# Experts: the order in which VectorE splits rows and weights, and what each layer waits for

## The edit

VectorE does the second half of the rows (c = 1) before weight pieces 6 and 7, where before it did them after. TensorE's hidden layer waits for the first four pieces of its expert's weights, and its second layer for all eight; before, the hidden layer waited for all eight.

```diff
@@ tensor, body
                     n = 2 * i + par
-                    pe.wait_ge(w_split, PIECES * (n + 1))
+                    pe.wait_ge(w_split, PIECES * n + PIECES // 2)
                     pe.wait_ge(gT_done, DC * n + DC)
...
                     scatter_last_of_previous(n)
+                    pe.wait_ge(w_split, PIECES * (n + 1))
                     pe.wait_ge(h_split, FC * n + FC + 2)
@@ vector, body
                         if more or par == 0:
+                            if t == 3:
+                                rows(n + 1, 1)
                             weights(n + 1, 1 - par, range(2 * t, 2 * t + 2))
-                            if t >= 2:
-                                rows(n + 1, t - 2)
+                            if t == 2:
+                                rows(n + 1, 0)
```

## What the kernel has to compute

```python
x = hidden_states.reshape(-1, d)                 # d = 256
tok = top_idx.T                                  # 8 experts x 512 tokens
gathered = x[tok]
h = gelu(einsum('ecd,edf->ecf', gathered, W1) + b1[:, None, :])      # f = 1024
out_e = einsum('ecf,efd->ecd', h, W2) + b2[:, None, :]
weighted = (out_e * w[..., None]).reshape(-1, d)
out = zeros_like(x).at[tok.reshape(-1)].add(weighted)
```

## The kernel as it stood

| | |
|---|---|
| time, median of 3 runs | 1468.22 us (1467.8 to 1468.3) |
| the profiled execution's own time | 1465.05 us |
| its span in the trace | 1463.3 us |
| TensorE busy | 1366.2 us (93%) |
| VectorE busy | 1022.6 us (70%) |
| ScalarE busy | 849.6 us (58%) |
| L1889, second layer, three forms | 73.8 + 72.5 + 72.4 us |
| TensorE waiting in L1879 for L1966 and for L1972, experts from 1220 us on | 4.8 us and 1.9 us |

### One profiled run, no edit

How to read it: one execution, slowest core, us unless ns; L and a number is a source line. 1 busy time by engine, 2 the same in 40 slices (tenths; PEclk the granted TensorE clock), 3 DMA queues, 4 the chain that set the end, 5 groups by cost and what they waited for, 6 DMA issues and landing times. The chain is left out here.

```text
span 1463.3 us, 39165 instructions
## 1 busy us (share of the span) xinstructions
PE 1366.2 (93%) x16495; PEld 847.5 (58%) x16495; DVE 1022.6 (70%) x1808; ACT 849.6 (58%) x1146; POOL 350.6 (24%) x494
## 2 busy tenths in 40 slices
PE   4999999999999999999999999998888659999998
PEld 2445555555555555555555554354655349898987
DVE  5677777777777777777777897365664346776765
ACT  2337777776777776777776778832556333323331
POOL 5213333101133101133201000440444243232200
PEclk8999999999999999999999999999999869999999
DMA  8845655533356523355433220286200073222200
GB/s 291 272 158 184 210 168 189 164 95 113 124 166 196 166 86 125 107 187 186 158 101 99 70 82 19 78 273 219 92 11 24 29 241 103 80 73 72 72 1 29
DMA packets 83452, 186.96 MB, mean 128 GB/s; under 512 B 10232, under 2 KB 39256, under 8 KB 81240
## 3 DMA queue, kind: packets, MB, share of 16 engines
q1 hardware_dynamic: 70040, 141.48, 29.1%
q10 hardware_dynamic: 10368, 37.75, 8.0%
q0 software_dynamic: 2880, 5.38, 1.5%
HBM read 136.31 MB, written 47.71 MB: 126 GB/s over the span
## 5 line engine op out<-in xcount | busy, mean ns | idle before, releaser
L783 DVE TENSOR_REDUCE max_parts<-ring 128x1 f32<-128x512 f32 x1024 | 642.9, 686 | 192.9 <-PE ring L551 192.2
L710 ACT ACTIVATE prob<-score 128x1024 f32<-128x1024 f32 x512 | 521.0, 1025 | 104.3 <-PE score L597 104.2
L610 PE MATMUL low<-prob,val 128*17 128x256 f32 x4096 | 320.4, 385 | 0.3 <-ACT head_out L704 0.2
L551 PE MATMUL ring<-stack,qs 64*128 64x512 f32 x1024 | 274.0, 494 | 9.7 <-DMA stack<-mask_rows 8.6
L551 PEld LDWEIGHTS ring<-stack,qs 64*128 64x128 f32 x1024 | 111.5, 183 | 220.8 <-issue 118.8
L597 PEld LDWEIGHTS score<-qs,stack 64*128 64x128 f32 x2048 | 213.8, 185 | 27.4 <-ACT prob L710 15.2
L597 PE MATMUL score<-qs,stack 64*128 64x256 f32 x2048 | 225.7, 282 | 0.0
L335 POOL CAST k_part<-k_full 128x256 fp32r<-128x256 f32 x134 | 53.4, 398 | 351.3 <-ACT k_full L676 307.5
L512 PE MATMUL ring<-ctxr,weights 128*32 128x256 f32 x1792 | 117.4, 379 | 0.0
L610 PEld LDWEIGHTS low<-prob,val 128*17 128x17 f32 x4096 | 68.0, 95 | 70.5 <-ACT prob L710 0.6
L337 POOL TENSOR_TENSOR k_part<-k_full,k_part 128x256 fp32r<-128x256 f32 x134 | 98.4, 734 | 10.8
(11 more groups left out here) (224 smaller groups left out, 1856.8 us busy)
## 6 DMA issues: line engine op xcount, KB each, us to landing
stack<-k_parts SPq DMA_DIRECT2D x192, 256.0 KB
ctxr<-in_ctx ACTq DMA_DIRECT2D x72, 512.0 KB, 3.6
k_parts<-k_part SPq DMA_DIRECT2D x64, 512.0 KB, 4.0
e_w<-in_L_ffn_W SPq DMA_DIRECT2D x16, 1024.0 KB, 7.5
s_stack<-attn_parts SPq DMA_DIRECT2D x48, 256.0 KB, 4.2
attn_parts<-s_prob SPq DMA_DIRECT2D x32, 256.0 KB, 3.8
qs<-q_parts SPq DMA_DIRECT2D x36, 64.0 KB
stack<-mask_rows SPq DMA_DIRECT2D x64, 32.0 KB
```

The costliest lines, as they stand in the source:

```text
L551: pe.matmul(bank[:], qs[64 * j:64 * j + ROWS, V % QU, pair, qh * P:(qh + 1) * P], stack[V % 2][64 * j:64 * j + ROWS, pair, chunk * 512:(ch ...
L610: mm = pe.matmul(acc[32 * hq:32 * hq + DH + 1, :], val[U // QU % 2][:, kt, 4 * (U % QU) + hq, :], prob[s % 4][:, hq % 2, hq // 2, :], star ...
L710: act.activation(prob[s % 4][:], score[s % 2][:], ACT.Exp).then_inc(exp_done, 1)
L783: dve.tensor_reduce(max_parts[:, m // NMAX % 2, 4 * j + 2 * pair + qh, chunk:chunk + 1], ring[SLOT["max", m] % RING][:], AX.X, ALU.max).th ...
```

## Forecast, written ahead of the run

TensorE sets the pace at the seven expert borders, waiting for VectorE's rows behind two weight pieces. 7 borders x 1.1 us = 7.7 us, less 0.5 us for the loop, gives 7.2 us: 1461.0 us, between 1459.8 and 1464.0.

## On the chip

Run time went down by 0.55%.

| | before | after |
|---|---|---|
| time, median of 6 runs each | 1467.66 us | 1459.12 us (1457.48 to 1460.33) |
| the profiled execution's span | 1463.3 us | 1456.0 us |
| first hidden matmul starts at | 1191.21 | 1192.21 |
| last sums (VectorE, eight L2012 / L2015) start at | 1457.29 | 1449.95 |
| between these two | 266.08 us | 257.74 us |

The medians are 8.5 us apart. The ratio is 0.9945, with a 95% interval from 0.9935 to 0.9954, which is 8.1 us less (6.8 to 9.5). A second measurement of the same kernel is among the experiments. In the two traces, the experts take 8.34 us less. The 1.00 us by which the after trace reaches them later comes from the stages ahead, which the change doesn't touch: in the six traces here (this table's two and the four of the experiments) the first hidden matmul starts anywhere from 1191.21 to 1193.18.

The account below looks back on a forecast made before the run.

Parts of the forecast that it names:

- Main cause: At the seven borders between experts, TensorE idles 0.96 us for VectorE's second half of the rows, behind two weight pieces (1.29 us).
- Where TensorE gets free: At each border TensorE sees the rows at 1291.17, is free at about 1291.25; hidden layer opens 1.12 us earlier, 7.7 us in sum.
- taking off 0.5 us for the loop: At borders where the loop turns back or ends, a cost hidden in today's gap takes 0.5 us off the 7.7 us gain.
- The way to the other side: In seven expert stretches, denser TensorE stream gets clock 0.95, costing about 12 us, time about 1473 us; chance of slower 0.02.
- The first expert: At the first expert nothing is gained, because its weights are split before its rows anyway.

## Review

### Why the prediction was right in direction and 1.9 us too slow

The kernel was forecast at 1461.0 us, between 1459.8 and 1464.0, down from 1468.22 us; it took 1459.12 us.

**Main cause, right.** TensorE stood idle for 0.96 us at five and 0.93 us at two of the seven borders between experts, because VectorE did the second half of the gathered rows behind two weight pieces (1.29 us) that the next hidden layer doesn't use. With the rows first and the hidden layer waiting for its own four pieces in place of all eight, the step from the start of the last scatter matmul to the start of the first hidden one fell from 1.24 to 0.12 us; over the seven borders that is 7.8 of the 8.3 us that the experts won in the two traces. Both parts of the change are needed: with the order changed alone the kernel took 1467.36 us, with the waits changed alone 1467.88 us, against 1467.10 us before. With the rows behind one piece in place of two it took 1462.84 us, about half the gain. The Trainium skill, in "Perfetto Trace Analysis", section "Optimization Strategy", says to find the gaps on the most-contended engine and then to make what they depend on start sooner or complete faster; the trace agrees, with 7.8 us of gaps closed at the seven borders. The same section says that the same gap repeating on that engine can mean too little buffer space; here it meant an order, since a reorder and a moved wait closed it with every buffer as it was.

**Where TensorE gets free, right.** At the third border the forecast had TensorE see the rows done at 1291.17, just ahead of 1291.25, when its own stream of scatter matmuls would let it go on, in place of 1292.37: 1.12 us won at a border. The steps fell by 1.08 to 1.13 us, 7.79 us in sum (8.61 to 0.82), against the forecast 7.7 us. It is won more narrowly than the forecast's 0.08 us. In the changed kernel the rows end at 1289.68 and the first hidden matmul starts at 1289.90, but the weight load that belongs to it starts at 1289.81, 0.13 us after the rows' end, which is as long as TensorE took to react in the kernel before (0.13 to 0.14 us). Rows and TensorE are ready at about the same moment; no run moved the rows further up.

**The step that failed: taking off 0.5 us for the loop.** The forecast kept back 0.5 us for the borders where TensorE's loop turns back or ends, on the guess that a cost of the loop was hidden in the old gap. There is none to see: the changed kernel's steps are 0.11 and 0.12 us where the loop turns, 0.12 us where it ends, and 0.11 to 0.12 us where it goes straight on. Nor was the gain smaller there: the five borders that lead to a hidden layer inside the loop, the turns among them, gained 1.12 to 1.13 us, the last two 1.08 to 1.09 us. Nothing in the rows had shown such a cost; it was caution put into the sum as if it had been measured.

**The term that was missing: the restart.** The forecast priced only the gap. But a hidden layer that follows a pause takes 11.00 to 11.03 us and one that doesn't takes 10.91 us, where no table load falls into it; over the seven borders (79.29 to 78.64 us) that is 0.65 us more won. It could have been read before. In the kernel before, the first hidden matmul starts at 1292.37, the next two 0.33 and 0.23 us later, and the weight load of the first (PEld) starts with it and not ahead of it:

```profile
1292.36 0.19 PEld L1879 LDWEIGHTS e_ph<-e_gT_hi,e_w_hi 128*128 128x128 f32 x1 [1.16 <-issue]
1292.70 0.39 PE L1879 MATMUL e_ph<-e_gT_lo,e_w_hi 128*128 128x512 f32 x1
1292.93 0.40 PE L1879 MATMUL e_ph<-e_gT_hi,e_w_lo 128*128 128x512 f32 x1
```

In the changed kernel, where the matmul starts at 1289.90, that load starts under the last scatter matmul, and the next matmul follows 0.25 us after the first:

```profile
1289.81 0.19 PEld L1879 LDWEIGHTS e_ph<-e_gT_hi,e_w_hi 128*128 128x128 f32 x1
1290.15 0.40 PE L1879 MATMUL e_ph<-e_gT_lo,e_w_hi 128*128 128x512 f32 x1
```

So it is at all seven borders: the load starts 0.00 to 0.03 us ahead of its matmul before, 0.09 to 0.12 us ahead after. That would account for the 0.1 us; no run changed the load alone. Gaps and restarts give 7.79 + 0.65 = 8.44 us, and the stage in the two traces fell by 8.34 us: the first hidden layer took 0.02 us more, and the rest of the eight experts together 0.08 us more.

**The base.** The forecast subtracted from 1468.22 us, the median of three runs. Six runs gave 1467.66 us, so 0.56 us of the miss of 1.9 us is the starting point; the loop's 0.5 us and the restart's 0.65 us are most of the rest. The lower bound, 1.2 us under the forecast, had room for one of these but not for the three together (1.71 us), nor for the spread of the stages ahead of the experts, which open the first hidden layer up to 2 us apart from trace to trace.

**The way to the other side, not taken.** A denser TensorE stream might have been granted less clock, at a cost of some 12 us. From 1226 to 1440 us the granted clock is 1.00 in the changed kernel, the upper of its two levels (2.4 GHz), as before. The hint that the forecast went by, a mean of 0.95 from 1424 to 1463 us in the kernel before, was misread: cut in two (below: the window, busy times of TensorE, its weight loads, VectorE, ScalarE and GpSimd, then granted clock, DMA share, GB/s), TensorE has 1.00 while it is busy for 32.94 of 33 us, and 0.66 as the mean of the last 6 us, in which it was busy for 0.25 us. The low clock belonged to an idle TensorE, not to a dense one.

```profile
1424.00:1457.00 33.00, 32.94 (x228) 30.24 (x226) 17.02 (x33) 5.51 (x8) 0.00 (x0) 1.00 0.00 0
1457.00:1463.00 6.00, 0.25 (x2) 0.00 (x0) 2.74 (x8) 0.00 (x0) 0.00 (x0) 0.66 0.51 175
```

The Trainium skill, in "TensorE: Matmul & The Clock Gate", section "What's actually happening", says that the default state is the throttled one and that activity releases it; by that rule a denser stream loses no clock, and the trace agrees: in the changed kernel TensorE was busy for 163.79 of the 166 us from 1258 to 1424, at 1.00.

**The first expert, right.** The forecast gave it no gain, because its weights are split ahead of its rows in either kernel. Its wait of 1.5 us for the rows is in both traces.

### What to carry to other kernels

Where two engines meet at a border, list what the waiting engine needs first, and let the supplier make that first; then look whether the wait names only that, because an order and a wait that still asks for everything give nothing (1467.36 us against 1467.10 us), and neither does the finer wait without the order (1467.88 us). Price a closed gap by the distance between starts, not by the idle time in the bracket: here 1.12 us from the starts, and another 0.1 us for the slower restart behind the gap, where the bracket said 0.96 us. A deduction for something that no row shows belongs in the range, not in the sum.

### What the runs showed of the hardware that was not expected

- TensorE's restart after a pause costs about 0.1 us, about the same for the two lengths of pause measured: the hidden layer took 11.0 us after 0.96 us and after 0.35 us idle, and 10.91 us after none, all at a granted clock of 1.00. After a pause its first weight load starts 0.00 to 0.04 us ahead of the matmul, in a stream without a pause 0.09 to 0.12 us ahead.
- The profile's releaser can be wrong between two waits of the same engine: two waits of 0.93 us were put down to the weights at the last two borders, and were still so in a kernel that no longer waited for those pieces there. There TensorE started 0.10 us after the end of the rows and 0.70 to 0.71 us after the end of the pieces, just as in the kernel before (0.10 and 0.70 us), where the two ends could already have been compared.
- How long TensorE took to go on after what it waited for differed with where its code stood. With the order alone changed, the hidden matmul started 0.23 us after the last piece's end at the five borders that lead to a hidden layer inside the loop (1294.51 to 1294.74 at the third), and 0.05 to 0.06 us after it at the two that lead to one written out behind the loop. In the kernel before, after the end of the rows, it was 0.13 to 0.14 us at those five and 0.10 us at those two. With the order alone the wait for the rows still stands in TensorE's program behind the wait for the pieces that ended last; that this second wait costs more inside the loop would fit, but no run tells. Why is open.
